# An attention and expert kernel whose short path is driven by one written list of steps

**Profiler page.** The page is one execution under the profiler, slowest core; times in us unless marked ns, Lnnn a source line. Parts: engine busy times, 40 slices in busy tenths (PEclk is TensorE's granted clock), DMA queues, the critical chain, the costliest instruction groups (busy, mean ns, idle before and its releaser), DMA issues.

```text
span 138.8 us, 2846 instructions
## 1 busy us (share of the span) xinstructions
PE 104.7 (75%) x765; PEld 84.7 (61%) x765; DVE 84.4 (61%) x293; ACT 69.0 (50%) x362; POOL 57.6 (41%) x91
## 2 busy tenths in 40 slices
PE   5988899798889999899477370381998999894410
PEld 5966566447656787687366260270997998893400
DVE  1325587589677996899865982561817476765010
ACT  0316473927988499879480010334361776473000
POOL 7569602005363432244852367023035265555320
PEclk9999999999999999999977997555589999999655
DMA  4989999999998000000100001301022323000000
GB/s 111 353 279 308 275 272 274 256 208 366 339 292 276 8 2 0 5 0 0 41 5 0 2 19 40 77 27 31 5 80 67 93 63 73 22 31 18 18 2 7
DMA packets 17626, 15.09 MB, mean 109 GB/s; under 512 B 1288, under 2 KB 14772, under 8 KB 17600
## 3 DMA queue, kind: packets, MB, share of 16 engines
q1 hardware_dynamic: 16096, 11.99, 34.1%
q10 hardware_dynamic: 704, 1.70, 3.5%
q0 software_dynamic: 800, 1.10, 2.5%
HBM read 8.92 MB, written 6.19 MB: 109 GB/s over the span
## 4 chain that ended last, share of the span: by engine, by line
PE 56%; DVE 18%; issue 13%; POOL 5%; DMA 3%; ACT 1%; SPq 0%; DVEq 0%; POOLq 0%
PE bank L874 11%; PE bank L886 9%; PE bank L998 6%; PE bank L1021 6%; PE bank L805 4%; PE bank L916 3%; PE bank L1006 3%; PE bank L958 3%; DVE neg_max L1435 2%; PE bank L972 2%; POOL regions L543 2%; DVE probs_T L1472 2%; PE bank L894 2%; PE bank L995 2%; DMA regions<-token_rows,row_of 2%
## 5 line engine op out<-in xcount | busy, mean ns | idle before, releaser
L709 ACT ACTIVATE probs<-bank,neg_max 128x64 f32<-128x64 f32 x128 | 37.9, 347 | 8.2 <-DVE neg_max L1435 8.2
L709 ACT ACTIVATION_READ_ACCUMULATOR probs<-bank,neg_max 128x1 f32 x128 | 30.4, 241 | 0.0
L562 POOL TENSOR_TENSOR probs<-probs,inv_sum 128x512 f32<-128x512 f32 x16 | 16.7, 1042 | 32.3 <-DVE inv_sum L1468 32.3
L1021 PEld LDWEIGHTS bank<-vo,probs_T 128*128 128x128 f32 x128 | 16.8, 200 | 12.9 <-DVE token_rows L1478 6.3
L1021 PE MATMUL bank<-vo,probs_T 128*128 128x128 f32 x128 | 18.6, 290 | 5.0 <-DVE token_rows L1478 2.8
L652 ACT ACTIVATE w_qkv<-bank,b_stage 128x128 f32<-128x128 f32 x52 | 14.9, 371 | 10.6 <-PE bank L874 10.6
L886 PE MATMUL bank<-w_sb,w_qkv 128*128 x104 | 15.9, 302 | 4.8 <-issue 4.7
L886 PEld LDWEIGHTS bank<-w_sb,w_qkv 128*128 128x128 f32 x104 | 14.2, 212 | 5.2 <-issue 5.2
L998 PE MATMUL bank<-zero_padded,normed_T 128*128 128x512 f32 x32 | 16.3, 592 | 0.0
L604 POOL DMA_INDIRECT out_x<-vo,token_of x10 | 10.0, 999 | 14.8 <-DVE vo L1620 10.0
L1435 DVE TENSOR_REDUCE neg_max<-bank 128x8 f32<-128x512 f32 x16 | 11.0, 688 | 4.7 <-PE bank L998 4.6
(11 more groups left out here) (165 smaller groups left out, 186.5 us busy)
## 6 DMA issues: line engine op xcount, KB each, us to landing
regions<-empty_row SPq DMA_DIRECT2D x1, 4224.0 KB, 25.2
w_sb<-in_L_ffn_W SPq DMA_DIRECT2D x1, 2048.0 KB, 26.3
vo<-regions SPq DMA_DIRECT2D x15, 66.0 KB, 1.8
x_tok<-in_x SPq DMA_DIRECT2D x2, 256.0 KB, 5.5
w_qkv<-in_L_xattn_Wk ACTq DMA_DIRECT2D x1, 512.0 KB, 4.7
w_qkv<-in_L_xattn_Wq ACTq DMA_DIRECT2D x1, 512.0 KB, 6.4
w_qkv<-in_L_xattn_Wv ACTq DMA_DIRECT2D x1, 512.0 KB, 8.4
wo_sb<-in_L_xattn_Wo SPq DMA_DIRECT2D x1, 512.0 KB, 9.7
```

The source lines that it names most:

```text
L562: pool.tensor_tensor(p, p, inv, ALU.mult).then_inc(short["normalised"], 1)
L709: last = act.activation(probs[:, n % 2, g, c], short_score_bank(n, g)[:, c], ACT.Exp, bias=neg_max[:, n % 2, g, i:i + 1], accum_out=row_su ...
L1021: last = pe.matmul(out_bank[:, 0:D], probs_T[:, g, k * P:(k + 1) * P], vo[:, (b % 2) * 8 + r * 4 + i, :], start=g == 0 and k == 0, stop=g ...
```

**Starting point.**

| what | value |
|---|---|
| time, median of 3 | 139.92 us (139.77 to 140.66) |
| time of the profiled execution, and its span | 140.55 us, 138.8 us |
| busy TensorE, VectorE, ScalarE, GpSimd | 104.7, 84.4, 69.0, 57.6 us |
| busy TensorE of 50-63 us, and its granted clock | 12.36 us, 1.00 |
| busy TensorE of 76-88 us, and its granted clock | 4.37 us, 0.87 |
| busy TensorE of 93-99 us, and its granted clock | 2.36 us, 0.50 |
| busy TensorE of 110-118 us, and its granted clock | 7.93 us, 1.00 |
| busy TensorE of 131-139 us, and its granted clock | 1.45 us, 0.50 |

**Reference program.**

```python
x = x + xattn(layernorm(x), ctx, ctx, mask, ...)   # x: (4, 256, 128), ctx: (4, 512, 128), 16 heads of 64
x = x + ffn(layernorm(x), ...)
# ffn: top-1 of 8 experts
logits = x_flat @ w_gate + b_gate
route_p, route_idx = max(softmax(logits)), argmax(softmax(logits))
h = relu(einsum('nd,edm->enm', x_flat, W1) + b1[:, None, :])
y = einsum('enm,emd->end', h, W2) + b2[:, None, :]
out = y[route_idx, arange(n)] * route_p[:, None]
```

**Modification.**

- The generator is replaced by a written list of 281 steps; every engine walks it and takes the steps that are its own. Semaphores are derived from the list.
- Routing has four groups, [0,1,2,3], [4,5], [6], [7]. The buffers of the routing hold all eight tiles instead of two.
- Names ending in `.v` and `.s` say which engine copies a bank (VectorE, ScalarE). Keys 1, the values 2, some of the folds, `vo` and four of the `turn_drain` and some of the `h_drain` go to ScalarE; `probs_T` has three buffers instead of two.
- Early expert tiles, the counts and the late table are steps of the list; the late tiles follow in the If body (`finish`). The path for other masks has its own copy of them.
- In the nest for the late tiles `If (used > i)` becomes `If (used == i)`, with the two bodies exchanged.
- The first normalisation of x goes from GpSimd to VectorE; warm-up products are 4 and 4 instead of 7 and 6 at the start, 12 instead of 6 before the late tiles; the loads of the biases are issued first on GpSimd. Ranks and counts sum the onehots of all tiles before, and the running sum `seen` goes.

```diff
-    EARLY_BATCHES = B - 2
+    EARLY_GROUPS = 1
     EARLY = 3
     ALL = EARLY + TILES
 
-    ROUTED = [[QT * b + j for j in range(QT)] for b in range(B - 1)] + [[QT * (B - 1) + j] for j in range(QT)]
+    ROUTED = [[0, 1, 2, 3], [4, 5], [6], [7]]
+    GROUPED = len(ROUTED)
+    EARLY_TOKENS = sum(len(r) for r in ROUTED[:EARLY_GROUPS]) * P
     SPARE = TILES - NT
     LAST = NT - 1
+    WARM = 12
+    WIDEST = max(len(r) for r in ROUTED)
...
+        SHORT_STEPS = """
+        ctx_turn | x_statistics 0 | mask_bias | ctx_drain | keys 0 | x_power 0 | bias_turn | keys 1 | bias_drain
+        wq_turn 0 | bias_column | x_normalise 0 | keys 2 | wq_drain 0 | keys_drain.s 0 | wq_turn 1 | keys_drain.s 1
+        keys_drain.s 2 | fold 0 | fold_drain.s 0 0 | values 0 | fold 1 | x_statistics 1 | wq_drain 1 | values_drain.v 0
+        fold_drain.s 0 1 | fold_drain.s 1 0 | keys 3 | fold 2 | x_turn 0 | keys_drain.v 3 | x_power 1 | fold_drain.s 1 1
+        x_drain.s 0 | fold 3 | fold_drain.v 2 1 | routing_constants | score 0 | fold_drain.s 3 0 | fold_drain.v 2 0
+        x_normalise 1 | fold_drain.s 3 1 | values 1 | score 1 | score 2 | values 2 | max 0 | exp 0 | max 1 | inverse 0
+        score 3 | x_turn 1 | values_drain.v 1 | exp 1 | x_bo | multiply 0 | max 2 | exp 2 | max 3 | score 4 | inverse 1
+        max 4 | inverse 2 | x_drain.v 1 | multiply 1 | multiply 2 | values_drain.s 2 | exp 3 | values 3 | turn 1
+        score 5 | values_drain.v 3 | max 5 | turn 2 | vo 0 | turn_drain.v 2 | turn_drain.v 1 | vo_drain.s 0 0 | turn 0
+        exp 4 | score 6 | vo_drain.v 0 1 | inverse 3 | vo 1 | turn_drain.v 0 | out 0 | max 6 | inverse 4 | dead_rows
+        exp 5 | score 7 | exp 6 | multiply 3 | multiply 4 | max 7 | out 1 | x1 0 | turn 3 | inverse 5 | score 8
+        vo_drain.v 1 1 | vo_drain.v 1 0 | out 2 | turn 4 | multiply 5 | turn_drain.v 3 | max 8 | out 3 | turn_drain.v 4
+        x1 1 | exp 7 | exp 8 | inverse 6 | turn 5 | multiply 6 | score 9 | inverse 7 | out 4 | turn 6 | turn_drain.v 5
+        max 9 | out 5 | turn_drain.v 6 | multiply 7 | x1 2 | turn 7 | out 6 | score 10 | turn_drain.v 7 | out 7 | max 10
+        x1 3 | exp 9 | score 11 | ln2 0 | max 11 | inverse 9 | inverse 8 | score 12 | exp 10 | h_power 0 | normalise 0
+        max 12 | multiply 8 | score 13 | multiply 9 | exp 11 | inverse 10 | h_T 0 | multiply 10 | turn 8 | h_drain.s 0
+        logits 0 | max 13 | score 14 | turn_drain.v 8 | turn 10 | choose 0 | rank 0 | exp 12 | rank_drain 0
+        early_counts | gates 0 | turn 9 | early_counts_read | turn_drain.s 9 | vo 2 | score 15 | vo_drain.s 2 0
+        place 0 | max 14 | exp 13 | inverse 12 | scatter 0 0 | vo_drain.v 2 1 | out 8 | vo 3 | inverse 11
+        turn_drain.s 10 | early_table | out 9 | multiply 11 | turn 11 | x1 4 | multiply 12 | turn_drain.v 11
+        inverse 13 | vo_drain.v 3 0 | out 10 | turn 12 | vo_drain.s 3 1 | scatter 0 1 | max 15 | out 11 | exp 14
+        inverse 14 | x1 5 | ln2 1 | multiply 13 | scatter 0 2 | turn_drain.s 12 | turn 13 | turn_drain.v 13 | out 12
+        h_power 1 | multiply 14 | normalise 1 | out 13 | x1 6 | h_T 1 | exp 15 | turn 14 | h_drain.s 1 | logits 1
+        ln2 2 | turn_drain.s 14 | scatter 0 3 | h_power 2 | inverse 15 | multiply 15 | choose 1 | out 14 | normalise 2
+        rank 1 | rank_drain 1 | gates 1 | place 1 | turn 15 | h_T 2 | h_drain.s 2 | turn_drain.v 15 | out 15 | x1 7
+        logits 2 | early_stage 0 | choose 2 | late_constants | scatter 1 0 | early_slots 0 | scatter 1 1 | ln2 3
+        rank 2 | early_stage 1 | rank_drain 2 | h_power 3 | gates 2 | early_slots 1 | early_turn 0 | normalise 3
+        early_turn 1 | early_turn_drain 0 | early_turn_drain 1 | early_stage 2 | place 2 | h_T 3 | h_drain.v 3
+        early_slots 2 | scatter 2 0 | logits 3 | early_hidden 0 | choose 3 | gates 3 | early_turn 2 | rank 3
+        early_hidden 1 | rank_drain 3 | place 3 | early_turn_drain 2 | counts | early_relu 0 | scatter 3 0
+        early_result 0 | early_hidden 2 | late_table | early_relu 1 | early_result 1 | early_relu 2 | early_finish 0
+        early_result 2 | early_finish 1 | early_finish 2
+        """
+        short_steps = [(step.split()[0], *map(int, step.split()[1:])) for step in SHORT_STEPS.replace("\n", "|").split("|") if step.strip()]
+        SIGNALS = ("ctx_turn", "ctx_drain", "keys", "keys_drain", "wq_turn", "wq_drain", "bias_column", "x_turn", "x_drain", "fold",
+                   "fold_drain", "values", "values_drain", "vo", "vo_drain", "mask_bias", "score", "max", "exp", "inverse",
+                   "multiply", "turn", "turn_drain", "out", "h_T", "h_drain")
+        short = {kind: sem(f"short_{kind}") for kind in dict.fromkeys(kind for kind, *_ in short_steps)
+                 if kind.split(".")[0] in SIGNALS}
+
+        def done(kind, *at):
+            name = next(name for name in (kind, kind + ".v", kind + ".s") if (name, *at) in short_steps)
+            return short[name], 1 + [step for step in short_steps if step[0] == name].index((name, *at))
+
+        def vo_done(b, r):
+            return short["vo"], 2 * b + r + 1
+
+        def score_bank_of(h):
+            return banks[(2, 0, 1)[h % 3]]
...
-            def normalise_first():
-                pool.wait_ge(rstd_ready, 1)
-                x_flat = x_tok[:].rearrange("p b j d -> p (b j) d")
-                for t in range(NT // 2):
-                    last = pool.tensor_scalar(normed[:, t, 1:D], x_flat[:, t, 1:D], mean_var[:, t, 0:1], rstd[:, t:t + 1],
-                                              ALU.subtract, ALU.mult)
-                last.then_inc(normed_ready, 1)
...
-                with pool.If(used > i):
-                    scatter_result(i)
-                    scatter_from(i + 1)
-                with pool.Else():
-                    pool.wait_ge(result_scattered, 16 * i)
...
+                    with pool.If(used == i):
+                        pool.wait_ge(result_scattered, 16 * i)
+                    with pool.Else():
+                        scatter_result(i)
+                        scatter_from(i + 1)
...
+                    elif kind == "vo_drain.s":
+                        b, r = at
+                        act.wait_ge(*vo_done(b, r))
+                        act.activation(vo[:, (b % 2) * 8 + r * 4:(b % 2) * 8 + r * 4 + 4, :],
+                                       vo_bank[r][:].rearrange("p (k d) -> p k d", d=D), ACT.Copy).then_inc(short["vo_drain.s"], 1)
...
+                    elif kind == "turn_drain.s":
+                        h, = at
+                        act.wait_ge(*done("turn", h))
+                        act.activation(probs_T[:, h % 3, :], turn_bank[h % 2][:], ACT.Copy).then_inc(short["turn_drain.s"], 1)
...
             pe.wait_ge(consts_made, 3)
-            warm_up(banks[0], 7)
+            warm_up(banks[0], 4)
             pe.wait_ge(far_min_ready, 1)
             for j in range(QT):
                 last = pe.matmul(banks[5][0:1, 0:1], far_min[:, j:j + 1], ones[:, 0:1], start=(j == 0), stop=(j == QT - 1))
             last.then_inc(flag_filled, 1)
-            warm_up(banks[0], 6)
+            warm_up(banks[0], 4)
             pe.wait_ge(flag_ready, 1)
+            def finish_early():
+                pe.wait_ge(logits_drained, GROUPED)
+                count_all()
+                result_tile(0)
+                turn_rows(2)
+                hidden_tile(1)
+                hidden_tile(2)
+                pe.wait_ge(ranks_drained, GROUPED)
+                result_tile(1)
+                result_tile(2)
+
+            def finish():
+                pe.wait_ge(x1_ready, NT)
+                warm_up(out_bank, WARM)
+
+                def from_tile(i):
+
+                    if i == ALL:
+                        result_tile(i - 1)
+                        return
+                    with pe.If(used == i):
+                        result_tile(i - 1)
+                    with pe.Else():
+                        hidden_tile(i)
+                        result_tile(i - 1)
+                        from_tile(i + 1)
+
+                pe.wait_ge(table_ready, 1)
+                used = pe.value_load(used_tiles[0:1, 0:1], min_val=NT, max_val=ALL)
+                turn_rows(EARLY)
+                hidden_tile(EARLY)
+                for i in range(EARLY + 1, NT):
+                    hidden_tile(i)
+                    result_tile(i - 1)
+                from_tile(NT)
+
             flag = pe.value_load(short_flag[0:1, 0:1], min_val=0, max_val=1)
             with pe.If(flag == 1):
                 short_attention()
+                finish()
             with pe.Else():
                 full_attention()
-            pe.wait_ge(logits_drained, B + 1)
-            pe.matmul(work_bank[0:1, 0:E], ones_bf[:, 0:1], seen[:], start=True, stop=False)
-            pe.matmul(work_bank[0:1, 0:E], ones_bf[:, 0:1], onehot[:, 0, :], start=False, stop=True).then_inc(counts_filled, 1)
-            result_tile(0)
-            turn_rows(2)
-            hidden_tile(1)
```

(137 more changed lines are left out.)

739 lines of the change are left out of this document (354 added, 385 removed).

**Forecast.** Bounds: nearly gapless matmuls until the last attention output, then a chain of latencies (24.3 us to the first late expert product). Terms -8 - 4.7 + 2.9 - 1 = -10.8 us, from 139.9 to 129 us, range 123 to 134.5.

**Effect.** Faster: a run takes 4.4% less time than it did.

The changed kernel takes 135.43 us (median of ten, 132.95 to 136.11) where the kernel before takes 139.94 us. The ratio is 0.9563, with a 95% interval of 0.9514 to 0.9613. Here and in the experiments the medians are of all executions, while the ratios count only those within 1.5% of the fastest of their kernel, which for the changed kernel are four of the ten, so that its ratio stands for about 133.8 us. The profiled execution took 133.89 us with a span of 132.1 us, against 140.55 and 138.8 us before.

A forecast was written before the change was run, and what follows sets the result against it.

The forecast's parts named there:

- The stretch before the late tiles: Last residual to first late expert product, 24.3 us: waits of 2.88 and 3.16 us go, counts and late table unqueued; about -8 us.
- The end of TensorE's work: TensorE's 3.48 us jump over unused tile bodies and slow last eight products (2.08 instead of 0.89 us) nearly all saved: -4.7 us.
- the forecast's strongest objection: Late tiles: five jumps over If bodies, at long-jump price 17.4 us, kernel about 146 us; slower by over 1%: 0.05.
- The new jump on GpSimd: After its last wait GpSimd must jump over the long Else, with nothing to hide it: +2.9 us.
- The rest: Attention stage and shorter warm-up: -1 us, with the same products and TensorE nearly full.

**Why the prediction was right in direction and too large in size.**

The forecast was 129 us (123 to 134.5). The ratio stands for 133.8 us, inside the range by 0.7 us; the median of all ten, 135.4, lies outside. The forecast came from four terms: -8 us between the last residual and the first late expert product, -4.7 at the end of TensorE's work, +2.9 for a new jump on GpSimd, -1 for the rest; in sum -10.8, where the spans moved by -6.7, the times by the ratio by -6.1 and the medians by -4.5 us. All four came out on the slow side of what was forecast, so that nothing evened out.

**Main cause of the outcome.** The gain is that of two parts that need each other. With the tail moved into the If body and the Ifs reversed, but the old order of steps, the kernel took 138.1 us (before: 139.9). With the new list of steps but the tail behind the If/Else as before it took 142.6 us, slower than before; with the twelve warm-up products ahead of the late tiles left out of that kernel as well, it took 139.1 us, no different from the 139.5 us of the kernel before beside it. Both together give 133.8. The reason is what TensorE does behind its early expert tiles. In both kernels with the new list these are done near 96 us. In the changed kernel the late tiles' code follows in line, 24 warm-up passes take 2.68 us, and the first late product starts at 99.5 us. With the tail behind the Else TensorE stands for 3.29 us and again for 2.02 us, its granted clock in that stretch is 0.56, the warm-up passes take 5.65 us, and the first late product starts at 107.4 us. So 5.3 of the 7.9 us between the two starts are the stands, and 3.0 are warm-up at half the clock (0.5 go the other way, as that kernel reached this point earlier). The list makes the tiles ready for an early start, and the placement of the code lets it be used. Two things stay open: the changed kernel was not run without its twelve warm-up products, and the place of the tail and the reversed Ifs were never changed one without the other.

**The stretch before the late tiles, forecast -8 us: right, a little smaller.** Between the last residual and the first late expert product it went from 24.3 to 17.7 us, -6.6. That VectorE's wait of 3.16 us for the first early tile and TensorE's 2.88 us without instructions would both go was right. With the placement alone the stretch is 103.16 - 82.91 = 20.3 us, so about 4.1 us are the placement and 2.5 us more the list on top of it. The forecast put what it took beyond the two waits down to counts and late table that no longer queue; it had no term for the clock, which moved here as well: between 96 and 100 us it was 0.50 before, and 1.00 both with the placement alone and in the changed kernel. The Trainium skill, in "Runtime: NRT & Kernel Launch", Instruction fetch mechanics, says that a taken branch to a page outside the current window has to fetch that page before the engine can go on. The traces agree in kind: 2.88 us on TensorE before, 3.29 and then 2.02 us more with the list alone, 2.4 us on GpSimd at the end. They show packets on the queues that load instructions in these stretches (4 between 93.0 and 96.1 us before), but not which engine's jump a packet serves.

**The end of TensorE's work, forecast -4.7 us: mis-sized, -3.1 measured.** This is the stretch from the first late product to the last scatter (27.2 to 24.1 us). What the forecast counted was nearly all there: between the start of the last tile's first products and that of its last ones 3.55 us went (5.90 to 2.35), the 3.48 us without instructions among them, and the last eight products take 1.15 instead of 2.07 us. What is missing are two things that it put at nothing, and products at 1.15 instead of 0.89 us. First, the chain at the end moved to GpSimd, whose scatters follow each other every 2.0 us at best (starts in the changed kernel's timeline):

```profile
117.51 1.20 POOL L567 DMA_INDIRECT out_x<-vo,token_of  x1 [1.41 <-DVE vo L1603]
...
119.69 0.97 POOL L567 DMA_INDIRECT out_x<-vo,token_of  x1 [0.79 <-POOL token_of L564]
...
121.66 0.97 POOL L567 DMA_INDIRECT out_x<-vo,token_of  x1 [0.80 <-POOL token_of L564]
...
123.63 0.97 POOL L567 DMA_INDIRECT out_x<-vo,token_of  x1 [0.79 <-POOL token_of L564]
```

The last one waited for the one before it, not for the result: from the end of TensorE's last products to the last scatter it is 2.2 us, 0.5 more than before. Second, the rounds of the last late tiles grew: the four from the product at 108.41 us to that at 117.95 us took 9.5 us, where before the four from 115.79 to 124.48 us took 8.7. The same four rounds took 9.5 to 9.7 us in all six kernels with the reversed Ifs and 8.7 to 9.1 us in the three with the old ones. This is also the answer to the forecast's strongest objection, that each late tile's short jump might cost as much as the long one (5 x 3.48 = 17.4 us): it cost some 0.2 us a round.

**The new jump on GpSimd, forecast +2.9 us: right mechanism, +3.8 measured.** The stretch behind the last scatter grew from 3.7 to 7.5 us. With the path for other masks left out it is 5.1 us, and the time falls to 131.6 us, so the jump over that path is 2.4 us of it, a little less than forecast. The other 1.4 us the forecast did not have, and no run isolated them; the instruction queues move one packet in the 5.1 us, none in the 3.7 and four in the 7.5. This is the largest loss that the change brings.

**The rest, forecast -1 us: -0.8 measured, and that is luck: it is a sum of larger things that the forecast did not see.** The bias loads were put ahead of the making of the identity on GpSimd, so the first warm-up product started at 4.50 instead of 1.59 us and the first score at 21.1 instead of 16.4 us. The list made up for it: the eighth transposition of probabilities started at 46.3 instead of 52.1 us, and then the lead was lost again. At the routing of four tiles as one group TensorE stood for 2.0 us, the ninth started at 56.2 us (54.8 before), and the clock fell (0.59 from 56 to 61 us). The clock is not what ate the lead: filling that gap with nine warm-up products kept the score product at 1.02 instead of 1.91 us, but did not move the time beyond its interval (ratio to before 0.952, against 0.956), and the last residual came at 82.30 us with the gap filled and without it in two executions that had their first score at the same 23.18 us (in the one without it the bias loads were issued late).

**Not foreseen: a wider spread of the times.** The start's warm-up was cut from 13 to 8 products, and the forecast priced that only as time saved. In the traces of the six kernels that have the list and eight products at the start, the first key products took 1.10 us in four and 2.04 us in two, where the first score came 2.1 us later. That costs about 0.5 us at the last residual, and one of the two executions took 134.11 us, so it does not explain times between 132.95 and 136.11 us. The other one took 136.02 us, and in it TensorE's clock was still at 0.50 from 92 to 96 us (1.00 in the changed kernel's trace), with the first late product 1.4 us later. Whether the longer times of the changed kernel have the same cause is open, since its trace is of an execution of 133.89 us. With twelve products at the start six times lay within 1.2 us of each other (134.2 to 135.4) instead of ten within 3.2 us, which settles nothing about the cause.

**What to carry to other kernels.**

Where a run-time branch skips a large body, look at what each engine does next on either side: a long jump cost 2.4 to 5.3 us here, on the path each time, and moving the tail in front of it only put it at the end of the kernel. A schedule that makes work ready earlier was worth nothing here while the code for that work lay behind such a jump (139.1 us without the extra warm-up, 142.6 us with it), so change both together and time each alone. When the last engine of the chain changes, its own cadence becomes the limit (2.0 us from scatter to scatter here); look it up before adding up what the old one saves.

**What the runs showed of the hardware that was not expected.**

- The wait behind a long jump can come in two parts: 3.29 us, three passes, then 2.02 us, on TensorE with the tail behind the Else.
- The granted clock does not show every slow stretch. The key products at half rate (2.04 us for four of 128x256) lie in a window whose granted clock reads 1.00, as does the same window with products of 1.10 us. The window of 8 to 12 us, first the slow start (gap filled), then the changed kernel:

```profile
8.00:12.00 4.00, 3.44 (x13) 2.22 (x12) 1.37 (x9) 0.38 (x1) 1.60 (x2) 1.00 0.94 280
```

```profile
8.00:12.00 4.00, 3.44 (x17) 2.57 (x17) 1.90 (x12) 1.13 (x4) 1.60 (x2) 1.00 0.97 297
```

The same busy time holds 13 instead of 17 matmul records. The durations, not the clock column, tell the two apart.
- A half rate in one stretch need not cost what it takes: key products and a first score 2.1 us late left 0.5 us at the last residual (82.30 against 81.79 us).
